# Two-layer graph attention over 16 graphs: per-tile prefix sums, rows spread through memory, a third graph in flight

## What was changed

- The prefix sums of a tile go out without a carry (`preC` is gone). The last sums of the eight tiles are loaded as a small table (`tot`), two products with a triangle turn them into carries (`cmm`, `cc`), these are stored (`cd`), and after each gather of sum rows a second indirect DMA with an add (`gacc`) adds the carry row of the node's tile to the gathered row.
- The three score rows are no longer spread by 8 products each. One transpose puts the columns into 8 or 16 partitions (`srow`, `abt`), a copy (`src`, `abc`) and a store (`srd`, `abd`) put them to memory, and a broadcast load (`srl`, `abl`) brings them to all partitions.
- `h` and `preT` take turns on banks 4 and 5 (before: 4 to 6), `tr` has bank 6, `mlp2`, `res` and `den` bank 7. The elu of layer 1 is taken in the second half of `got`; the residual is loaded into `post` and added there; layer 2's sum is normalised in `act2`. `hrow` has 4 tiles in place of 8.
- The orders are new and reach three passes back (before: two).

```diff
-            sp.dma_start(sums_dram[0:1, H:2 * H], u2[0:1, 0, :]).then_inc(row0_stored, 16)
+            sp.dma_start(sums_dram[0:NT * (P + 1):P + 1, H:2 * H], u2[0:NT, 0, :]).then_inc(row0_stored, 16)
...
+                    elif kind == "tot":
+                        hold(tr_done, T(8, 0, ahead))
+                        for i in range(4):
+                            hold(s_stored[i], T(64, 64, ahead))
+                        for m in range(2):
+                            sp.dma_start(carry[0:NT, m * H:(m + 1) * H],
+                                         sums_dram[m * P:NT * (P + 1):P + 1, m * H:(m + 1) * H]).then_inc(totals_loaded, 16)
+                    elif kind == "cd":
+                        hold(carry_ready, T(1, 1, ahead))
+                        hold(w_ready1, T(8, 0, ahead))
+                        sp.dma_start(carry_dram, carry[0:NT, :]).then_inc(carry_stored, 16)
+                    elif kind == "abd":
...
+                    elif kind == "abl":
+                        hold(ab_stored, T(16, 16, ahead))
+                        hold(p_top, T(16, 0, ahead))
+                        sp.dma_start(alpha_beta[:], row_dram[0:2, :].rearrange("(o s) n -> o (s n)", o=1)
+                                     .to_broadcast([P, 2 * N])).then_inc(ab_loaded, 16)
...
-                        wait(pool, r_ready, T(8, n - 3, ahead))
+                        if n == 3:
+                            wait(pool, carry_stored, T(16, 16, ahead))
+                        wait(pool, tr_done, T(8, n - 3, ahead))
...
+                    elif kind == "gacc":
+                        wait(pool, got_loaded[n % 4], T(32, 16 * (n // 4 + 1), ahead))
...
+                        pool.indirect_dma_start(
+                            got[:, n % 4, :], None, carry_dram,
+                            bass.IndirectOffsetOnAxis(ap=split_tile[:, n:n + 1], axis=0),
+                            compute_op=ALU.add).then_inc(carried[n % 4], 16)
...
-                    elif kind in ("preT", "preC"):
+                    elif kind == "preT":
                         k, m = tile_sum(n)
-                        acc = ps[:, 4 + n % 3, :]
...
+                        if n >= 2:
                             wait(pe, sums_read, T(16, n - 1, ahead))
-                            edge = P - 1 if m else 0
-                            pe.matmul(acc, ident[:, edge:edge + 1].to_broadcast([P, P]), s_out[:, (n - 2) % 4, :],
-                                      start=False, stop=True).then_inc(rest_done, 1)
+                        pe.matmul(ps[:, 4 + n % 2, :], steps[:, n % 4, :], h_sorted[:, k, 0:H], start=True, stop=True)\
+                          .then_inc(tri_done, 1)
+                    elif kind == "cmm":
+                        wait(pe, totals_loaded, T(32, 32, ahead))
+                        wait(pe, sums_read, T(16, 16, ahead))
+                        for m, first in enumerate((1, 2 * P)):
+                            last = pe.matmul(ps[:, 4 + m, :], tri[0:NT, first:first + P],
+                                             carry[0:NT, m * H:(m + 1) * H], start=True, stop=True)
+                        last.then_inc(carry_done, 1)
...
-                        for t in range(NT):
-                            last = pe.matmul(ps[:, 2 + t // TH, block_of(t % TH)],
-                                             key_pos[:, t:t + 1].to_broadcast([P, P]), ident[:], start=True, stop=True)
-                        last.then_inc(seen_row_done, 1)
-                    elif kind in ("aspr", "bspr"):
+                        pe.transpose(ps[0:NT, 2, 0:P], key_pos[:], ident[:]).then_inc(seen_row_done, 1)
+                    elif kind == "abt":
                         wait(pe, cols_ready, T(1, 1, ahead))
...
+                        pe.transpose(ps[0:2 * NT, 2, 0:P], ab_cols[:], ident[:]).then_inc(ab_done, 1)
```

More of the change, by code:

```diff
@@ L60 @@
+        krowc:0:0 hrow:2:0 exp:1:2 low:0:1 krowc:1:0 low:1:1 ee:0:1 eee:0:1 frowc:0:0 low:2:1 hrow:3:0 sign:0:0
+        sign:1:0 exp:2:2 low:3:1 sign:2:0 ee:1:1 eee:1:1 sign:3:0 exp:3:2 sign:4:0 exp:4:2 part:0:2 part:1:2
+        part:2:2 part:3:2 low2e:0:2 e21:0:2 e22:0:2 hrow:4:0 exp:5:2 low2e:1:2 sign:5:0 e21:1:2 exp:6:2 e22:1:2
+        hrow:5:0 sign:6:0 exp:7:2 hrow:6:0 sign:7:0 scale:0:2 part:4:2 part:5:2 part:6:2 low2e:2:2 part:7:2 e21:2:2
+        e22:2:2 relu2:0:1
         """,
     "DVE": """
-        add:0:2 add:1:2 var:0:2 dsum:0:1 rsum:1:2 comb:0:1 comb:1:1 comb:2:1 shift:0:2 xtlo:0:0 comb:3:1 max:0:1
@@ L63 @@
[L63 to L67, removed]
@@ L68 @@
[L68 to L70 removed]
+        add:2:3 ranki:1:1 add:3:3 var:1:3 max:4:2 max:5:2 shift:1:3 v:4:2 comb:6:2 v:5:2 comb:7:2 top:0:1 max:6:2
+        max:7:2 ridx:0:1 v:6:2 v:7:2 gap:0:1 k2a:0:2 k2b:0:2 xtlo:0:0 seen:0:2 seen:1:2 seen:2:2 seen:3:2 seen:4:2
@@ new lines @@
+        seen:5:2 seen:6:2 actlo:0:0 seen:7:2 actlo:1:0 rows2:0:2 actlo:2:0 actlo:3:0 xtlo:1:0 actlo:4:0 actlo:5:0
+        topm:0:2 topm:1:2 msk:0:2 msk:1:2 topm:2:2 actlo:6:0 topm:3:2 msk:2:2 msk:3:2 actlo:7:0 topm:4:2 comb:0:1
+        dsum:0:1 comb:1:1 topm:5:2 msk:4:2 comb:2:1 msk:5:2 comb:3:1 max:0:1 f2col:0:0 f1:0:0 rank:0:0 rank:1:0
+        rank:2:0 rank:3:0 topm:6:2 ranki:0:0 topm:7:2 msk:6:2 msk:7:2 topm:8:2 topm:9:2 msk:8:2 topm:10:2 msk:9:2
+        topm:11:2 msk:10:2 max:1:1 rsum:0:2 topm:12:2 topm:13:2 msk:11:2 v:0:1 msk:12:2 msk:13:2 topm:14:2 add:0:2
@@ L71 @@
+        topm:15:2 msk:14:2 msk:15:2 add:1:2 var:0:2 max:2:1 rank:4:0 v:1:1 shift:0:2 max:3:1 v:2:1 rank:5:0 rsum:1:2
+        rank:6:0 rank:7:0 comb:4:1 v:3:1 comb:5:1
         """,
@@ L95, in build @@
     sorted_dram = nc.dram_tensor("sorted_rows", [N, HW], F32, kind="Internal").ap()
-    sums_dram = nc.dram_tensor("sums", [N + 1, 2 * H], F32, kind="Internal").ap()
+    sums_dram = nc.dram_tensor("sums", [NT * (P + 1), 2 * H], F32, kind="Internal").ap()
+    carry_dram = nc.dram_tensor("carry", [NT, 2 * H], F32, kind="Internal").ap()
+    row_dram = nc.dram_tensor("rows", [3, N], F32, kind="Internal").ap()
     den_dram = nc.dram_tensor("den", [N, 2], F32, kind="Internal").ap()
@@ L135, in build @@
         ident = sb("ident", [P], F32, 4)
-        b1_sb = sb("b1_sb", [KH], F32, 4)
-        b2_sb = sb("b2_sb", [KO], F32, 4)
-        b2_less = sb("b2_less", [KO], F32, 4)
+        small = sb("small", [39], F32, 4)
+        b1_sb = small[:, 0:4]
+        b2_sb = small[:, 4:6]
+        b2_less = small[:, 6:8]
+        add_pair = small[:, 8:10]
+        ones = small[:, 10:12]
+        neg_one = small[:, 12:13]
+        neg_half = small[:, 13:17]
+        top1 = small[:, 17:18]
+        neg_top = small[:, 18:20]
+        low2 = small[:, 20:21]
+        low2_all = small[:, 21:22]
+        lift = small[:, 22:23]
+        rsum2 = small[:, 23:27]
+        var_eps = small[:, 27:31]
+        rstd = small[:, 31:35]
+        shift = small[:, 35:39]
         v1_sb = sb("v1_sb", [KH, 2], F32, 4)
         v1_split = sb("v1_split", [KH, 4], F32R, 4)
[L141 to L144, removed]
         f1 = sb("f1", [NT], F32, 4)
-        top1 = sb("top1", [1], F32, 4)
-        neg_top = sb("neg_top", [2], F32, 4)
         gap = sb("gap", [NT], F32, 4)
         ratio = sb("ratio", [NT], F32, 4)
+        f2_col = sb("f2_col", [NT], F32, 4)
         rank_f = sb("rank_f", [NT], F32, 4)
@@ L203, in build @@
         area = sb.end
-        hrow = sb("hrow", [NT, HW], F32, 4)
+        post = sb("post", [2, KH, 2 * P], F32, 4)
         over = Map()
[L206 to L209, removed]
         over.end = area
@@ L235, in build @@
         got = sb("got", [4, 2 * H], F32, 4)
[L236 to L239, removed]
+        over.end = sb.end - 8 * H
+        carry = over("carry_sb", [2 * H], F32, 4)
+        seen_junk = sb("seen_junk", [N], U8, 1)
+        seen_row = sb("seen_row", [N], F32, 4)
+        act2_t = sb("act2_t", [KO, 2, 2 * P], F32, 4)
         act2 = sb("act2", [NT, O], F32, 4)
         h2 = sb("h2", [NT, O + 4], F32, 4)
-        alpha = sb("alpha", [N], F32, 4)
-        beta = sb("beta", [N], F32, 4)
+        alpha_beta = sb("alpha_beta", [2, N], F32, 4)
+        rows_out = sb("rows_out", [P], F32, 4)
         p = sb("p", [RING, BANK], F32, 4)
@@ L268, in build @@
         y_stored = [sem("y_stored0"), sem("y_stored1")]
-        scattered, sorted_loaded = sem("scattered"), sem("sorted_loaded")
+        scattered = [sem(f"scattered{i}") for i in range(4)]
+        sorted_loaded, key_put = sem("sorted_loaded"), sem("key_put")
         s_stored = [sem(f"s_stored{i}") for i in range(4)]
         den_stored, den_gathered = sem("den_stored"), sem("den_gathered")
+        carried = [sem(f"carried{i}") for i in range(4)]
+        totals_loaded, carry_done, carry_ready, carry_stored = (
+            sem("totals_loaded"), sem("carry_done"), sem("carry_ready"), sem("carry_stored"))
+        ab_done, ab_ready, ab_stored, ab_loaded = sem("ab_done"), sem("ab_ready"), sem("ab_stored"), sem("ab_loaded")
```

(126 more changed lines are left out.)

194 lines of the change are left out of this document (80 added, 114 removed).

## The computation

```python
def _gat(inp, adj_mask, W, a):
    h = inp @ W
    f1, f2 = h @ a[:F, 0], h @ a[F:, 0]
    e = leaky_relu(f1[:, :, None] + f2[:, None, :], 0.2)
    if adj_mask is not None:
        e = where(adj_mask > 0, e, -9e15)
    return elu(einsum('bij,bjf->bif', softmax(e, axis=2), h))

out = relu(x @ mlp1_w + mlp1_b)                      # 256 -> 512
out = elu(_gat(out, None, W_fc, a_fc)) + out         # layer 1: no mask, 512
out = relu(out @ mlp2_w + mlp2_b)                    # 512 -> 256
out = relu(elu(_gat(out, adj, W_hand, a_hand)) + out)  # layer 2: masked, 256
result = layernorm(x + out)
```

## Where the time went without the edit

| | before |
|---|---|
| time, median of 3 runs | 2352.79 us |
| time of the profiled execution | 2360.72 us |
| span of the profiled execution | 2359.0 us |
| TensorE busy | 2160.9 us (92%) |
| VectorE busy | 1400.0 us (59%) |
| ScalarE busy | 1343.1 us (57%) |
| GpSimd busy | 606.8 us (26%) |
| mean granted TensorE clock | 0.948 of full |
| bytes moved by DMA, mean rate | 327.61 MB, 139 GB/s |
| share of TensorE in the chain that ended last | 75% |

### Profiler output for the unedited kernel

How to read it: one execution, slowest core, us unless ns; L and a number is a source line. 1 busy time by engine, 2 the same in 40 slices (tenths; PEclk the granted TensorE clock), 3 DMA queues, 4 the chain that set the end, 5 groups by cost and what they waited for, 6 DMA issues and landing times.

```text
span 2359.0 us, 32149 instructions
## 1 busy us (share of the span) xinstructions
PE 2160.9 (92%) x9456; PEld 1619.9 (69%) x9456; DVE 1400.0 (59%) x2799; ACT 1343.1 (57%) x2172; POOL 606.8 (26%) x799
## 2 busy tenths in 40 slices
PE   4779999898999999999999999999999998999865
PEld 3548677685867768686776858677685867768554
DVE  5327465574756657475665847557584755747455
ACT  1345575646556564656656565665656666465643
POOL 1131403224041331404133140413314041331400
PEclk6889999999999999999999999999999999999987
DMA  4261534525254362525436152543615354261521
GB/s 156 92 204 51 185 122 146 180 95 184 92 177 147 127 198 85 179 98 183 147 124 201 69 181 106 183 152 114 205 69 180 110 174 165 103 214 59 182 72 45
DMA packets 210684, 327.61 MB, mean 139 GB/s; under 512 B 35603, under 2 KB 118291, under 8 KB 210581
## 3 DMA queue, kind: packets, MB, share of 16 engines
q1 hardware_dynamic: 177812, 225.69, 29.3%
q0 software_dynamic: 32768, 100.88, 12.7%
HBM read 175.31 MB, written 151.20 MB: 138 GB/s over the span
## 4 chain that ended last, share of the span: by engine, by line
PE 75%; DMA 12%; issue 4%; DVE 4%; ACT 3%; SPq 1%; POOL 1%; POOLq 0%; ACTq 0%; DVEq 0%
PE ps L713 12%; PE ps L640 10%; PE ps L645 8%; PE ps L662 7%; PE ps L619 5%; PE ps L621 5%; PE ps L620 5%; PE ps L673 4%; DMA got<-sums,split_i 3%; DMA resid<-act_rows 3%; PE ps L703 3%; PE ps L653 2%; DMA sums<-s_out 2%; DMA out_dram<-y 2%; PE ps L582 2%
## 5 line engine op out<-in xcount | busy, mean ns | idle before, releaser
L713 PE MATMUL ps<-h,p 128*128 128x259 f32 x2048 | 463.5, 384 | 6.9 <-ACT p L844 5.0
L713 PEld LDWEIGHTS ps<-h,p 128*128 128x128 f32 x2048 | 389.5, 191 | 84.6 <-issue 23.9
L490 POOL DMA_INDIRECT sorted_rows<-hrow,rank_i x128 | 154.5, 1207 | 939.0 <-DVE rank_i L989 815.7
L1059 DVE SCALAR_TENSOR_TENSOR p<-alpha,key_rest,beta 128x512 f32<-128x512 f32 x256 | 189.0, 749 | 249.5 <-PE ps L713 212.4
L640 PE MATMUL ps<-h_sorted,steps 128*128 128x512 f32 x512 | 253.8, 605 | 13.1 <-POOL steps L508 13.0
L796 ACT ACTIVATE s_out<-ps 128x512 f32<-128x512 f32 x256 | 152.0, 594 | 162.3 <-PE ps L645 153.8
L662 PE MATMUL ps<-post,w_sb 128*128 128x256 f32 x1024 | 234.0, 382 | 1.3 <-DVE post L1019 1.3
L662 PEld LDWEIGHTS ps<-post,w_sb 128*128 128x128 f32 x1024 | 194.9, 191 | 31.4 <-DVE post L1019 4.6
L645 PE MATMUL ps<-s_out,ident 128*128 128x512 f32 x448 | 215.6, 592 | 0.0
L508 POOL TENSOR_SCALAR steps<-tri,e_key 128x128 f32<-128x128 f32 x256 | 110.0, 437 | 400.2 <-PE ps L640 211.5
L619 PE MATMUL ps<-wf_hi,act_hi 128*128 128x512 f32 x512 | 205.9, 402 | 0.0
(11 more groups left out here) (144 smaller groups left out, 3784.0 us busy)
## 6 DMA issues: line engine op xcount, KB each, us to landing
sums<-s_out SPq DMA_DIRECT2D x256, 256.0 KB, 3.1
h_sorted<-sorted_rows SPq DMA_DIRECT2D x64, 513.0 KB, 5.7
act_rows<-act_f SPq DMA_DIRECT2D x128, 256.0 KB, 2.0
resid<-act_rows SPq DMA_DIRECT2D x64, 512.0 KB, 5.7
x_in<-x_dram SPq DMA_DIRECT2D x32, 512.0 KB, 5.2
y<-x_dram SPq DMA_DIRECT2D x32, 512.0 KB, 4.4
out_dram<-y SPq DMA_DIRECT2D x32, 512.0 KB, 5.6
adj_in<-adj_dram SPq DMA_DIRECT2D x8, 512.0 KB, 3.3
```

Source lines behind the costliest of these rows:

```text
L713: last = pe.matmul(ps[:, q, 0:H2 + 1], p[:, n % RING, block_of(q)], h2[:, j, 0:H2 + 1], start=(j == 0), stop=(j == NT - 1))
L1059: dve.scalar_tensor_tensor(p[:, n % RING, :], alpha[:, nodes(h)], key_rest[:, j:j + 1], beta[:, nodes(h)], ALU.add, ALU.max).then_inc(p_to ...
```

## Forecast, written ahead of the run

The prediction took TensorE to set the time: 2353 us less 273 us of its work gives 2080 us, plus 100 us of added idling, filling and draining gives 2180 us, with a range of 2085 to 2310 us.

## On the chip

Change in run time: +4.8%.

The changed kernel takes 2465.87 us (median of 4 runs, 2459.34 to 2467.90) against 2352.89 us: 1.0476 of the time before, 95% interval 1.0454 to 1.0497. It is 113 us slower.

What follows compares the result with a forecast made beforehand.

Steps and rivals of the forecast that it cites:

- 273 us of work off TensorE: TensorE, whole kernel: 312 us of carry products and spreads leave, 31 us of carry products and 8 us of transposes come.
- 100 us of waiting: TensorE, whole kernel: 4 us more idle a graph, 64 us in all, plus 36 us more of filling and draining.
- a second trip of perhaps the plain gather's 5.4 us: Gathered rows: each takes another trip through memory of perhaps 5.4 us, which the third pass of depth is there to hide.
- what leaves TensorE comes off the time: Steady stretch: TensorE, busy 1530 of 1600 us, sets the time, so removed work shortens it unless new waits arise.
- the 215.6 us that I had counted for them: TensorE's prefix sums: the old carry products, 448 records, take 215.6 us, which leave with the change.
- reckoned as hidden: Score rows' trip through memory: the third pass of depth hides it in the steady stretch; it stands bare when filling and draining.
- the price of the transposes: Score rows on TensorE: two small transposes a graph, 64 records against the spreads' 768, cost 8 us.
- the growth of filling and draining: Start and end of the kernel, where the memory trips stand bare: 36 us more.
- The strongest way to the other side: Accumulating gathers at several times 5.4 us make their chain set the pass: 18 us waiting a graph, 2404 us; slower: chance 0.13.

## Afterwards

### Why the prediction was wrong

The forecast was 2180 us; the kernel takes 2466. The forecast took 273 us of work off TensorE and added 100 us of waiting: 4 us a graph, and 36 us for filling and draining. In the profiles TensorE's busy time fell by only 82 us, and its idle time rose by 181 us. Both terms failed.

The main cause is the DMA that gathers carry rows and adds them to the rows already gathered. With these eight DMAs a graph left out, and all else kept, the kernel took 2279 us; with the same eight as plain gathers, 2329 us; as they are, 2466 us. So 187 us are theirs, 137 of them the add's, and without the add the kernel would have been 1% faster than before. The step of the forecast that failed here is the wait: it allowed a second trip of perhaps the plain gather's 5.4 us, hidden but for those 4 us a graph by the deeper order. Measured were 8.4 us to land, against 5.8 us for a plain gather in the same place, and 361 us of DMA time against 200 us for the same 67 MB. The Trainium skill, "DMA: Bandwidth & Descriptors", section "SWDGE vs HWDGE vs iDMA", says that an accumulating transfer can only be issued by GpSimd. Here these indeed share one queue with the scatters and the other gathers, and what is queued behind them comes later: VectorE waited 76.9 us for the small gathers of the denominators, 16.2 us with the plain second gather, and not at all without a second one. How the 137 us split between the later landing, the DMA time and GpSimd's longer issue was not tried.

A second step failed: "what leaves TensorE comes off the time". TensorE was 96% busy in the steady stretch, and I took that as its being the only limit. The kernel before, with only its carry products left out, became 57 us faster, a quarter of the 215.6 us that I had counted for them. Part of this is the figure itself. The time of a group overlaps that of its neighbours: all groups of TensorE before add up to 2717 us, and it was busy for 2160.9. Four records of the carry products follow each other in 1.72 us, so the 448 of them hold TensorE for about 193 us (an estimate). TensorE's busy time fell by 140 us in that run, and its idle time rose by 79. Most of that is a wait for the weights of the prefix sums, which rose from 13.0 to 72.0 us: GpSimd's written order issues four other gathers ahead of the last weight, and that stood 3 to 4 us a graph behind TensorE. So the work could not come off one for one in the old order. In the new order this obstacle is gone, but others are there: with the whole carry left out the time was 2266 us, still 86 us over the forecast with the carry in place, and TensorE was idle for 291 us, against 198 before. Which waits set that kernel's time was not tried apart, beyond the trip of the score rows.

That trip was reckoned as hidden. With its stores and broadcast loads left out the kernel took 2392 us, so it costs 74 us. It saves 96.3 us of TensorE's spreads for 11.1 us of transposes, and little of that comes through. The costs of trip and add were not tried together, so they may not be summed.

The price of the gaps was no term of the sum at all. TensorE idles 181 us more, and many a gap is followed by a stretch at half clock, so about 266 us more of its work are done at 1.2 GHz, and the unchanged products of layer 1 take 433 ns in place of 395. Behind one gap such products started every 0.43 us, and once the clock was back every 0.23 us; by that ratio the 266 us stand for some 120 us of lost time (an estimate). By that estimate it is the larger part of why TensorE's busy time fell by 82 us where 273 were forecast.

Right were the direction of TensorE's work, the price of the transposes within about 3 us, and the growth of filling and draining as a small item: 36 us forecast, about 11 found, if the passes are reckoned at their steady length. The strongest way to the other side, accumulating gathers at several times 5.4 us that set the pass, came nearest to the cause. Its condition did not hold, as they landed in 8.4 us, and its size, 2404 us, and its chance were too low; that the chain behind them sets the pass by itself is not shown.

The table of carries itself (loading the tiles' last sums, two products, a store) costs 12 us where the adding gathers are gone: without any carry the kernel took 2266 us, without the adding gathers 2279. TensorE's 51.6 us of waiting for that table looked like the larger sum, but another wait, for ScalarE, took its place when it went (60.9 us in place of 9.1).

### What to carry to other kernels

Before counting work off the busiest engine as time, ask how far behind it the next limit stands: leave that work out of the old kernel, time it, and read which wait grows. Here that was one engine's written order. Do not add up the times of groups that overlap. Give a DMA that adds its own price, from a run, and not that of a plain copy of the same bytes; it also delays what queues behind it. A gap on TensorE can cost its length and then some, through the clock, and a wait in the list is worth removing only if nothing else ends at the same time.

### What the runs showed of the hardware

- An indirect gather of 128 rows of 4 KB with an add in the DMA landed in 8.4 us (median) against 5.8 us for the same gather without it, took 1.8 times the DMA time (361 against 200 us for 128 of them, by the difference of the queue's share of the span to a run without them), and held GpSimd for 1.66 against 1.12 us.
- Behind a gap of 4 us in TensorE's work the granted clock was 0.67 over the next 10 us; over the kernel, 181 us more idle time came with about 266 us more of TensorE's work at half clock.
